# Turning the right halves of three row groups of an adjacency matrix by transposing DMAs instead of TensorE

## What was changed

For S = 1, 2, 3 only columns 0 to 1023 are still turned by TensorE (8 steps instead of 16). The right half of each row block is split as it lies: ScalarE writes the high part to `sa_h` (the memory of `sa`) and sums the rows on the way, VectorE writes the low part over the same half of `nat`, and two transposing DMAs issued from SP write `at_hi` and `at_lo`. Column sums of these halves are taken from `at_hi` and `at_lo` afterwards, for S = 1 and 2 on ScalarE, for S = 3 on VectorE. The first pair loads of `sa` come after the last transpose. At the start, 22 warming transposes run ahead of the parameter matmul and 9 behind it (12 and 17 before), the parameters are read after the weight's statistics, and the third block of `x` is turned after the first weight product instead of in its middle.

```diff
+        sa_h = sa[:, :, :, :].rearrange("p n k f -> p (n k f)").bitcast(F16).rearrange("p (s c) -> p s c", s=J)
+        nat_l = nat[:, :, :].rearrange("p j n -> p (j n)").bitcast(F16).rearrange("p (j h t c) -> p j h t c", j=J, h=2, t=2)
...
             def load_nat(S, j, h):
                 if S > 0:
-                    sp.wait_ge(tb_ready, (S - 1) * NB + 8 * h + 8)
-                    sp.wait_ge(rs_done, (S - 1) * 2 * J + h * J + j + 1)
+                    if h == 1 and S - 1 in DT:
+                        sp.wait_ge(tr_lo[S - 1, j], 16)
+                    else:
+                        sp.wait_ge(tb_ready, turned(S - 1) + 8 * h + 8)
+                        sp.wait_ge(rs_done, summed(S - 1, j, h) + 1)
...
+            def transpose_right(S, *js):
+                for j in js:
+                    k, c = slice(H, NB), slice((J * S + j) * P, (J * S + j + 1) * P)
+                    sp.wait_ge(nh_done, split(S, j) + 1)
+                    sp.dma_start_transpose(at_hi[:, k, c], sa_h[:, j, :]).then_inc(tr_hi[S, j], 16)
+                    sp.wait_ge(nl_done, split(S, j) + 1)
+                    sp.dma_start_transpose(at_lo[:, k, c], nat_l[:, j, 1, 0, :]).then_inc(tr_lo[S, j], 16)
...
+            for S in (1, 2):
+                transpose_right(S, 0, 1)
+                load_x(3 * S - 1)
+                transpose_right(S, 2)
+                if S == 2:
+                    load_x(6)
+                load_half(S + 1, 0)
+                load_nat(S + 1, 0, 1)
+                load_nat(S + 1, 1, 1)
+                transpose_right(S, 3)
+                load_nat(S + 1, 2, 1)
+                load_nat(S + 1, 3, 1)
...
+            def right_high(S, *js):
...
+                    nc.scalar.activation(sa_h[:, j, :], nat[:, j, N // 2:N], ACT.Copy, scale=s_a[:, S:S + 1],
+                                         accum_out=rowsum[:, S * J + j, 1:2]).then_inc(nh_done, 1)
+            def right_columns(S, *ks):
...
+                        nc.scalar.activation(dump_c[:, :], a[:, k, S * F:(S + 1) * F], ACT.Copy,
+                                             accum_out=s[:, k, S:S + 1]).then_inc(ls_done, 1)
...
+            def right_low(S, *js):
+                for j in js:
+                    dve.wait_ge(nh_done, split(S, j) + 1)
+                    nc.vector.scalar_tensor_tensor(out=nat_l[:, j, 1, 0, :], in0=nat[:, j, N // 2:N], scalar=s_a[:, S:S + 1],
+                                                   in1=sa_h[:, j, :], op0=ALU.mult, op1=ALU.subtract).then_inc(nl_done, 1)
...
-            at_low(1, 0, 1, 2, 3, 4)
+            at_low(1, 0, 1)
+            right_low(1, 0, 1)
             moments(0)
-            at_low(1, 5, 6, 7, 8, 9, 10, 11)
+            at_low(1, 2, 3)
+            right_low(1, 2)
+            at_low(1, 4, 5, 6, 7)
+            right_low(1, 3)
             moments(1)
-            at_low(1, 12, 13, 14, 15)
...
-            keep_warm(12)
+            keep_warm(22)
...
-            keep_warm(17)
+            keep_warm(9)
...
-                        if b == 0:
-                            turn_x(2)
-                        elif b + 3 < NB:
+                        if b == 1:
+                            turn_x(3)
+                        elif b > 1 and b + 3 < NB:
                             turn_x(b + 3)
...
             for m in range(J):
-                turn(1, *((4,), (5, 6, 7), (8, 9, 10, 11), (12, 13, 14, 15))[m])
+                turn(1, *((4,), (5, 6, 7), (), ())[m])
...
-                        if j == 0:
-                            pe.wait_ge(at_done, S * NB + k + 1)
+                        if k == H:
+                            pe.wait_ge(tr_hi[S, j], 16)
+                            pe.wait_ge(tr_lo[S, j], 16)
+                        elif k < H and j == 0:
+                            pe.wait_ge(at_done, turned(S) + k + 1)
                         times_q(S * J + j, k)
...
-            group(1, places([20, 24, 29, 32, 35, 37, 40, 42, 44, 46, 48, 50, 52, 54, 56, 58]))
-            group(2, places([12, 17, 23, 26, 29, 31, 33, 36, 38, 40, 43, 45, 47, 50, 52, 54]))
+            group(1, places([30, 34, 38, 41, 43, 45, 47, 49]))
+            group(2, places([28, 32, 35, 39, 41, 43, 45, 47]))
```

More of the change, by code:

```diff
@@ L33, in build @@
     H = NB // 2
+    DT = (1, 2, 3)
     LOADS = [(0, 1), (1, 1), (2, 2), (4, 4), (8, 4), (12, 4)]
@@ L64, in build @@
         dump = sb("dump", [P, N // 2], U8)
+        dump_c = sb("dump_c", [P, F], U8)
         wbn = dump[:, 0:24 * FC].bitcast(F32).rearrange("p (c s) -> p c s", c=FC)
@@ L82, in build @@
         colsum = sb("colsum", [P, NB, NS], F32)
+        lowsum = sb("lowsum", [P, NB, NS], F32)
         deg = sb("deg", [P, NB], F32)
@@ L160, in build @@
         rs_done = sem("rs_done")
+        nh_done = sem("nh_done")
+        nl_done = sem("nl_done")
+        tr_hi = {(S, j): sem(f"tr_hi{S}{j}") for S in DT for j in range(J)}
+        tr_lo = {(S, j): sem(f"tr_lo{S}{j}") for S in DT for j in range(J)}
+        rs_scaled = sem("rs_scaled")
+        cs_done = sem("cs_done")
+        ls_done = sem("ls_done")
         x2_ready = sem("x2_ready")
@@ L195, in z_home, with turns, turned, summed @@
             return zst[:, k % 2, :, :] if k < NZD else z[:, k, :, :]
+        def turns(S):
+            return NB // 2 if S in DT else NB
+        def turned(S):
+            return sum(turns(s) for s in range(S))
+        def summed(S, j, h):
+            return sum(J if s in DT else 2 * J for s in range(S)) + h * J + j
+        def split(S, j):
+            return J * DT.index(S) + j
         def spread_bank(S):
@@ L235, in load_z @@
             def load_z(k):
-                sp.wait_ge(tb_ready, NS * NB)
-                sp.wait_ge(rs_done, NS * 2 * J)
+                sp.wait_ge(tb_ready, turned(NS))
+                sp.wait_ge(rs_done, summed(NS, 0, 0))
+                for j in range(J):
+                    sp.wait_ge(tr_lo[NS - 1, j], 16)
                 sp.wait_ge(st_z[k % 2], 16 * (k // 2) + 16)
@@ L245, in load_pair @@
                 else:
-                    sp.wait_ge(s1_ready, NB)
+                    for j in range(2 * n, 2 * n + 2):
+                        sp.wait_ge(tr_hi[NS - 1, j], 16)
+                    sp.wait_ge(nl_done, J * len(DT))
                 G, p = n // H, n % H
@@ L268, in _ @@
             load_half(1, 1)
[L269 to L273, removed]
+            for S in (1, 2):
[10 more added lines that the diff above has]
+                load_nat(S + 1, 3, 1)
+                load_x(4 * S - 1)
+                if S == 1:
+                    load_x(4)
+            load_x(8)
+            transpose_right(3, 0, 1)
+            load_x(9)
+            transpose_right(3, 2, 3)
+            for m in range(10, NZD + 1):
+                load_x(m)
             load_pair(0)
             load_pair(1)
[L276 to L283, removed]
             for k in range(H - 2):
@@ L325, in _ @@
             nc.gpsimd.memset(colsum[:, :, :], 0.0).then_inc(consts, 1)
+            nc.gpsimd.memset(lowsum[:, :, :], 0.0).then_inc(consts, 1)
             nc.gpsimd.memset(rowsum[:, :, :], 0.0).then_inc(consts, 1)
@@ L331, in _ @@
             pool.wait_ge(w_step, 4)
-            pool.wait_ge(consts, 4)
+            pool.wait_ge(consts, 5)
             nc.gpsimd.tensor_tensor(wst[:, 6:7], wst[:, 5:6], nhalf[:, 0:1], ALU.pow).then_inc(w_tot, 1)
@@ L414, in sum_rows @@
             def sum_rows(S, j, h):
-                n = S * 2 * J + h * J + j
+                n = summed(S, j, h)
                 act.wait_ge(ld_nat[j][h], 16 * S + 16)
@@ L426, in at_high @@
                         act.wait_ge(sc_done, S + 1)
-                    act.wait_ge(tb_ready, S * NB + k + 1)
+                    act.wait_ge(tb_ready, turned(S) + k + 1)
                     nc.scalar.activation(at_hi[:, k, S * F:(S + 1) * F], ps[:, TB + k % 4, :], ACT.Copy,
                                          scale=s_a[:, S:S + 1], accum_out=colsum[:, k, S:S + 1]).then_inc(ah_done, 1)
+            def right_high(S, *js):
+                for j in js:
+                    act.wait_ge(sc_done, S + 1)
+                    act.wait_ge(ld_nat[j][1], 16 * S + 16)
+                    if split(S, j) >= J:
+                        act.wait_ge(tr_hi[DT[DT.index(S) - 1], j], 16)
+                        act.wait_ge(nl_done, split(S, j) - J + 1)
+                    nc.scalar.activation(sa_h[:, j, :], nat[:, j, N // 2:N], ACT.Copy, scale=s_a[:, S:S + 1],
+                                         accum_out=rowsum[:, S * J + j, 1:2]).then_inc(nh_done, 1)
+            def right_columns(S, *ks):
+                for k in ks:
+                    if k == H:
+                        for j in range(J):
+                            act.wait_ge(tr_hi[S, j], 16)
+                            act.wait_ge(tr_lo[S, j], 16)
+                    n = 2 * (H * DT.index(S) + k - H)
+                    for t, (a, s) in enumerate(((at_hi, colsum), (at_lo, lowsum))):
+                        if n + t > 0:
```

(133 more changed lines are left out.)

## The computation

```python
# layer 0: 4-bit quantised graph layer, then residual and layernorm
support   = relu((quant(x) / act_delta) @ (quant(w_norm) / wgt_delta) * act_delta * wgt_delta)
support_q = quant(support)
x = layernorm(x + adj @ support_q)                    # scale factors left out
# layer 1: symmetric adjacency, degree-normalised
a    = (adj + adj.T) * 0.5 + eye(N)
dinv = where(rowsum(a) > 0, rowsum(a) ** -0.5, 0)
y    = (1e-8 * ones) * (...)                          # Coefficient2 is adj here:
y    = (adj @ (dinv[:, None] * a * dinv[None, :])) @ x
x    = layernorm(x + y)
```

## Baseline

| what | value |
|---|---|
| median of 3 runs | 532.91 us (532.79 to 535.67) |
| the profiled execution's own time | 534.4 us |
| span of the profile | 532.5 us |
| granted TensorE clock, mean | 1.00 of full speed |
| TensorE matmul busy | 520.6 us, 98% of the span |
| VectorE, ScalarE, GpSimd busy | 313.4, 195.1, 96.5 us |

### One profiled run, no edit

One profiled execution on the slowest core, in us unless ns is written; L12 is line 12 of the kernel. 1 busy time (PEld: TensorE's weight loads), 2 busy tenths in 40 slices (PEclk: granted clock), 3 DMA queues, 4 the chain that ended last, 5 costly groups with the idle time before them and its releaser, 6 DMA issues.

```text
span 532.5 us, 6719 instructions
## 1 busy us (share of the span) xinstructions
PE 520.6 (98%) x2616; PEld 273.8 (51%) x2616; DVE 313.4 (59%) x468; ACT 195.1 (37%) x361; POOL 96.5 (18%) x185
## 2 busy tenths in 40 slices
PE   8799999999999999999999999999999999999996
PEld 7687756566565444444444444444444444444444
DVE  4798687988798664889979878842031211121122
ACT  3588786888784324323333324211011010000000
POOL 2454100435336464000000000000011010010001
PEclk9999999999999999999999999999999999999999
DMA  8900362959635642332332232303022112112111
GB/s 286 404 21 1 86 270 79 345 172 310 223 100 201 213 159 101 118 119 89 109 118 98 100 115 83 120 0 119 0 80 79 41 47 73 40 41 78 41 39 39
DMA packets 27239, 63.34 MB, mean 119 GB/s; under 512 B 2632, under 2 KB 2888, under 8 KB 27080
## 3 DMA queue, kind: packets, MB, share of 16 engines
q1 hardware_dynamic: 24816, 55.45, 30.7%
q0 software_dynamic: 2240, 7.34, 3.6%
q10 hardware_dynamic: 152, 0.13, 0.1%
HBM read 50.33 MB, written 11.53 MB: 116 GB/s over the span
## 4 chain that ended last, share of the span: by engine, by line
PE 59%; DVE 0%; ACT 0%; POOLq 0%; DVEq 0%; issue 0%; POOL 0%
PE ps L1083 31%; PE ps L1060 28%; DVE bb L729 0%; ACT bb L472 0%; POOLq L49 0%; DVE x1t L890 0%; DVE lnb L880 0%; DVEq L49 0%; DVE bst L883 0%; DVE mv L885 0%; POOL rv L387 0%
## 5 line engine op out<-in xcount | busy, mean ns | idle before, releaser
L1060 PE MATMUL ps<-nat,bb 128*128 128x512 f16 x768 | 166.1, 379 | 0.4 <-DVE bb L729 0.4
L1060 PEld LDWEIGHTS ps<-nat,bb 128*128 128x128 f16 x768 | 75.1, 98 | 91.2 <-DVE bb L729 0.9
L697 DVE SCALAR_TENSOR_TENSOR lnb<-ps,c,lnb 128x512 f32<-128x512 f32 x31 | 23.1, 746 | 130.6 <-PE ps L1083 130.3
L990 PE MATMUL ps<-q_u,at_hi 128*128 128x512 f16 x256 | 97.0, 379 | 0.0
L990 PE MATMUL ps<-q_u,at_lo 128*128 128x512 f16 x256 | 97.0, 379 | 0.0
L440 ACT ACTIVATE x1t<-lnb,rv 128x512 f32<-128x512 f32 x31 | 25.1, 811 | 173.7 <-POOL rv L360 173.7
L472 ACT ACTIVATE bb<-sa,dk 128x512 f16<-128x512 f32 x64 | 43.9, 716 | 101.9 <-DVE sa L713 57.0
L1083 PE MATMUL ps<-q_u,at_hi 128*128 128x512 f16 (+2 forms) x272 | 76.7, 366 | 0.0
L1083 PE MATMUL ps<-nat,at_hi 128*128 128x512 f16 (+2 forms) x272 | 76.7, 366 | 0.0
L729 DVE SCALAR_TENSOR_TENSOR bb<-sa,dk,bb 128x512 f16<-128x512 f32 x64 | 47.1, 763 | 32.1 <-ACT bb L472 31.8
L353 POOL TENSOR_TENSOR rv<-mv,cst 128x1 f32<-128x1 f32 x15 | 2.8, 188 | 291.2 <-DVE mv L702 291.2
(11 more groups left out here) (105 smaller groups left out, 481.5 us busy)
## 6 DMA issues: line engine op xcount, KB each, us to landing
nat<-in_adj_dram SPq DMA_DIRECT2D x32, 512.0 KB, 7.8
sa<-in_adj_dram SPq DMA_DIRECT2D x32, 512.0 KB, 3.6
lnb<-in_x_dram SPq DMA_DIRECT2D x16, 256.0 KB, 3.1
x_scratch<-x1t POOLq DMA_DIRECT2D x16, 256.0 KB, 2.8
lnb<-x_scratch SPq DMA_DIRECT2D x16, 256.0 KB, 2.7
out_dram<-x1t SPq DMA_DIRECT2D x15, 256.0 KB, 2.0
at_hi<-in_x_dram SPq DMA_DIRECT2D x3, 1024.0 KB, 13.2
z_scratch<-bb POOLq DMA_DIRECT2D x12, 256.0 KB, 4.0
```

The source lines that it names most:

```text
L697: nc.vector.scalar_tensor_tensor(out=ts[:, i, :], in0=src, scalar=scale, in1=xe[:, i, :], op0=ALU.mult, op1=ALU.add).then_inc(freed, 1)
L990: mm = nc.tensor.matmul(ps[:, m % J, :], a[:, k, m * P:(m + 1) * P], q_sb[:, k, :], start=(k == 0 and a is at_hi), stop=(k == NB - 1 and a ...
L1060: mm = nc.tensor.matmul(ps[:, u_bank(i), :], bb[:, n % 2, a, kk, j * P:(j + 1) * P], z[:, k, t, :], start=(k == 0 and a + t == 0), stop=(k ...
```

## On the chip

Change in run time: +3.9%.

| | before | changed |
|---|---|---|
| median | 533.62 us (532.79 to 535.67, 4 runs) | 554.28 us (552.79 to 556.07, 4 runs) |
| ratio, 95% interval | | 1.0388 (1.0351 to 1.0424) |
| the profiled span | 532.5 us | 551.6 us |
| TensorE busy | 520.6 us | 518.0 us |
| mean granted clock | 1.00 | 0.978 |

The kernel became 3.9% slower, about 20.7 us. In the two profiled executions TensorE's busy time fell by only 2.6 us, and its idle time rose by 21.7 us.

What follows compares the result with a forecast made beforehand. The prediction took TensorE as the bound, its matmuls busy 98% of the span. Its terms summed as 532.9 - 10.5 - 1.2 + 3.3 + 0.7 = 525.2 us; it forecast 525 us, range 521 to 533 us.

Steps and rivals of the forecast that it cites:

- What leaves TensorE's queue shortens the time, unless something new makes it wait: On TensorE, busy with matmuls 98% of the span at full clock: work taken off its queue shortens the time, barring new waits.
- The saving of 10.5 us for 96 transposes: On TensorE: 96 of the 256 turning transposes, at 0.109 us each, go away, 10.5 us less.
- The start, where the prediction saved 1.2 us: At the start, TensorE waits 2.04 us for the third block of x; turning it later saves about 1.2 us.
- the warming transposes only move: At the start, on TensorE: the warming transposes change place only; no term of the sum was given to them.
- A stall of 3.3 us where TensorE turns group 1's tiles: Row group 1: the low part for turning tile 7 is ready near 91 us, turns began at 87.11; 3.3 us more.
- Later ones of that kind at 0.7 us: After group 1's stall: later TensorE stalls of the same kind add 0.7 us.
- Each transposing DMA taken as under 4 us: In each row group of about 31 us on TensorE: eight transposing DMAs, each under 4 us.
- The degree chain had some 10 us of slack, so it stays hidden: The degree chain moves forward with TensorE's groups and, with some 10 us of slack, adds no time.
- The rival that the prediction named: Transposing DMAs run serially at 5 us, 40 us a group against 31: about 549 us; slower by over 0.5% had chance 0.15.

## Afterwards

### Why the prediction was wrong

The prediction was 525 us with 521 to 533 us as the range; the changed kernel took 554.28 us, 3.9% more than before.

The main cause is that the new way of the right halves lies between one group's scale and the next one's. In the kernel before, a half of a row block can be loaded anew as soon as TensorE has turned it and its rows are summed. In the changed kernel a right half is free only when it has been scaled and split, and the low part has been moved out by a transposing DMA. The left halves' loads need none of this, but SP issues them behind six transposing DMAs: those of group 2 at 90.13 us, where the last of their tiles had been turned by 87.2 us. The scale needs the largest value of all loads of its group, so the way from one group's scale to the next's went from 30 and 33 us to 39 and 40 us. TensorE, fed by it, stood still for 9.9 us at the spread, the matmuls from which every partition gets the group's largest value. With the new way kept for group 3 alone, where no later load waits for it, the scales were 30.1 and 33.3 us apart again, and the ratio fell from 1.0388 to 1.0053: the new way in groups 1 and 2 costs 0.0335 of 533 us, about 18 us. These are differences of whole kernels; the parts interact.

That this way costs is shown; what within it costs is shown only in part. With each transposing DMA cut to an eighth of its bytes, the two steps were 34.6 and 36.0 us and the time 9.6 us less, so the bytes are about half of it.

Step by step:

- "What leaves TensorE's queue shortens the time, unless something new makes it wait": the condition was the right one, and the sum had too little for it. TensorE was the bound before, but the next group's work reached it with little to spare (it waited 0.5 us at the spread of the largest value), and in the changed kernel it came later. The saving of 10.5 us for 96 transposes was a fair size (their count fell from 256 to 160 and their busy time by 11.8 us), but the waits outweighed it.
- The start, where the prediction saved 1.2 us: too small. Done alone in the kernel before, the start changes gave a ratio of 0.9909, some 4.9 us; they were not taken apart. The 2.04 us wait for the third block of x went. And "the warming transposes only move" was wrong: with 9 instead of 17 of them right ahead of it, in the changed kernel the matmul of the weight's mean began at 7.40 us instead of 9.03, and the first weight product at 13.59 us instead of 15.37.
- A stall of 3.3 us where TensorE turns group 1's tiles, since VectorE and ScalarE now split right halves first: right in kind, measured 2.09 us.
- "Later ones of that kind at 0.7 us", all that the sum held for waits behind the splits and the transposing DMAs: this is the step that failed worst. The prediction looked at the time of the transposing DMAs against the 31 us of a group, and did not follow what waits for them: the next group's right halves, and in SP's order the left ones too. Later waits at the turned tiles came to 1.0 us, but those at the spread of the largest value to 9.9 us. Behind each of these two waits the granted clock was 0.50, for 4.0 and 3.7 us; the 7 us that TensorE was busy in them would have been 3.5 at the full clock (an estimate from these stretches).
- Each transposing DMA taken as under 4 us: right as a median (3.6 us for the high parts, 3.3 us for the low), wrong at worst, 13.1 and 9.6 us, where those of a group's fourth block were queued behind six loads of 512 KB. Putting them ahead of these loads bounded them at 5.7 us and gave 2.3 us of time, hardly more than the noise. With one eighth of the bytes the time fell by 9.6 us although the worst landing was still 12.4 us, so their bytes mattered more than their place.
- "The degree chain had some 10 us of slack, so it stays hidden" (the chain from group 3's scale over the degrees to their inverse root): wrong, for what the change adds to its length was put at nothing. The column sums of group 3's right half, which ScalarE had taken along with its copies of the turned tiles, now stand in it. From group 3's scale to the inverse root it took 41.5 us instead of 32.6; with the column sums of all right halves left out it was 34.5 us. TensorE waited 11.4 us at the first big product where it had waited 0.4 us. With group 3 alone on the new way, the kernel was 0.0144 of 533 us, 7.7 us, slower than with the start changes alone.

The three parts, from the ratios: start 4.9 us less, group 3 7.7 us more, groups 1 and 2 17.9 us more, together 20.7 us more. By the intervals of the ratios each is good to about 2 us. The rival that the prediction named, transposing DMAs at 5 us each for 549 us, came near the time by luck: they did not take 5 us each, but stood between one group's scale and the next.

What stays open: with an eighth of the bytes 8.2 us of the longer steps stayed, and no run tells how much of that is the bare dependency, how much the order of SP's queue and how much the splits on ScalarE and VectorE. A version whose low part lies outside the memory that the next load fills was not tried, nor one that issues the left halves' loads ahead of the transposing DMAs.

### What to carry to other kernels

Before work is moved off the busiest engine, follow the buffer it reads: who may refill it, and when, is often decided by the work moved. Price the loop from one stage's result to the next stage's, not only the sum of work on each engine. And a by-product of the old path (here the column sums that came with a copy) is a new piece of work on the new one; see whose chain it joins.

### What the runs showed of the hardware

The transposing DMAs moved fewer bytes per share of the DMA engines than loads. Stretches of the changed kernel (stretch: length, busy times, granted clock, DMA share, GB/s), the first one mostly transposes, the second mostly loads, the last two right behind waits of TensorE:

```profile
80.00:90.00 10.00, 7.91 (x37) 4.09 (x36) 9.39 (x14) 9.02 (x22) 1.01 (x3) 0.83 0.80 149
90.00:103.00 13.00, 13.00 (x62) 5.93 (x61) 8.81 (x11) 6.45 (x11) 6.10 (x9) 1.00 0.98 319
...
115.00:119.00 4.00, 3.41 (x10) 1.77 (x11) 2.26 (x11) 1.67 (x5) 0.00 (x0) 0.50 0.01 4
...
155.30:159.00 3.70, 3.58 (x10) 1.59 (x11) 2.04 (x9) 1.85 (x5) 0.00 (x0) 0.50 0.03 11
```

Scaled to a full share (an estimate), 149 GB/s at 0.80 is 186 GB/s, and 319 at 0.98 is 326. The Trainium skill's page Advanced Engine Details and Errata, X-Bar Transpose (TRN2), says transposing DMAs are as fast as regular ones; by this stretch they were not, and the measurement decides. The changed kernel also has some 25,000 more packets under 512 B than the kernel before. The issue of a transposing DMA took SP 1.2 to 1.3 us as a rule and up to 7.7 us behind loads still in flight; that of a load of 512 KB took 0.33 us at the least.

After its wait of 4.09 us the granted clock was 0.50 from 115 to 119 us, that is 1.2 GHz, and matmuls began 0.43 us apart instead of 0.216. The Trainium skill's page TensorE: Matmul & The Clock Gate, Part 1, says that the array drops to half the clock when it has been idle; the trace agrees for the waits of 4.09 and 5.84 us. The length of a wait alone did not decide it here: behind a wait of 2.96 us the 48 matmuls from 204.42 us took 10.53 us, 0.22 us each, which is the full clock, while around the shorter wait of 2.09 us the granted clock was 0.83 in the mean of 80 to 90 us.
